# Sorting the tokens of two of four groups by expert in the first expert layer of a macaron block

## The chip, the cores and the metric

The kernel runs on one core of a Trainium2 chip. The metric is the time of one execution on the device in microseconds (us). Five engines work side by side, each through its own list of instructions in order, and wait for each other on semaphores: PE (TensorE, matmuls), DVE (VectorE), ACT (ScalarE), POOL (GpSimd) and SP (which here only issues DMAs).

## What is computed

2048 tokens of width 128 go through an expert layer, an attention layer and the same expert layer once more. Only the first expert layer changes:

```python
x = x + 0.5 * ffn(layernorm(x));  x = x + attn(layernorm(x));  x = x + 0.5 * ffn(layernorm(x))
# ffn(x): a shared expert for all tokens, and the two best of 8 experts for each token
shared = silu(x @ shared_gate.T) * (x @ shared_up.T) @ shared_down.T
scores, indices = top_k(sigmoid(x @ router.T + bias), 2);  scores /= scores.sum()
w = zeros(t, 8); w[token, indices] += scores          # six of eight weights are zero
combined = einsum("tei,eih,te->th", silu(x @ gate[e]) * (x @ up[e]), down[e], w)
return shared + combined
```

## The kernel before

**Tiles and jobs.** The tokens lie in four groups `g` of 512 (four chunks of 128). A job is one expert on one group: before, every expert (0 is the shared one) takes every group, so a layer is 36 jobs, and the unwanted experts of a token are multiplied by a weight of zero. A job has two units, one for each half `ih` of the 256 hidden columns; units are counted `u = 2 * job + ih`. Each float32 product is made of three f16 products (high by high, high by low part, low by high).

**A unit's chain.** PE makes gate and up with six matmuls of 512 columns (`unit`, lines 1250 to 1256). ACT makes `gate_s` (L341), DVE multiplies it with up into `h32` (`hidden`, L848), ACT copies the high part `h_hi` (L351), POOL subtracts to get the low part `h_lo` (L589, `rest_of`). PE then multiplies with the down matrix, 12 matmuls of 128 columns for half a group (`down_half`, L1236), and DVE adds the result to `x` with the token's weight (`add_half`, L837). The lists are written out by hand and staggered: on PE a unit stands with the down half of a job two or one earlier, unit `u` waits for `hidden(u - 2)`, and the down half that stands behind unit 2s waits for the low parts of job s - 2, the one behind unit 2s + 1 for those of job s - 1.

**Experts' weights.** ACT and DVE split an expert's weights into high and low f16 parts (`split_expert`, L291 and L709) once for each expert, between two jobs, while SP loads the next.

**Before and after the jobs.** At the start POOL fills constants, makes the normalization's reciprocal roots (`tokens`, L575 and L577), fills `blocks` (L599 to L607) and only then begins with low parts. DVE finds the two best experts (`route_best`, `route_which`, L786 and L792) and the weights beside jobs 3 to 5. After the last job, `moments`, `centre`, `apply`, `turn`, `high` and `low_part` normalize and transpose each group for the attention, and `prepare` makes its projections. The attention starts (PE, L1526) when all four groups are prepared. The attention and the second expert layer are not changed.

Of the kernel before, what the change touches and what calls it, by code (L numbers as in the profile page):

```python
# [15 lines left out]
ALU = mybir.AluOpType  # L16
# [34 lines left out]
SPF = NG * E  # L51
# [9 lines left out]
C_COS = C_IOTA + ER  # L61
# [4 lines left out]
def constants():  # L66
# [14 lines left out]
    out[:, C_IOTA:C_IOTA + ER] = np.arange(ER)[None, :]  # L81
    for at, f in ((C_COS, np.cos), (C_SIN, np.sin)):
        table = (f(angle).astype(np.float32) / np.float32(XS * WS)).reshape(NC, P, half).transpose(1, 0, 2)
        out[:, at:at + NC * half] = table.reshape(P, NC * half)
# [3 lines left out]
def macaron_kernel(nc, x_in, consts, w_ffn, w_router, router_bias, w_qkvg, w_low, w_slots, w_out, gnorm, out):  # L88
# [3 lines left out]
    with ExitStack() as ctx:  # L92
# [55 lines left out]
        clipped = sb("clipped", [P, 2, 2 * HM])  # L148
        slots = sb("slots", [P, 2, 2 * HM])
        rope_c = sb("rope_c", [P, 2 * D])  # L150
        rope_s = sb("rope_s", [P, 2 * D])
        qk = sb("qk", [P, 2, 2 * D])
        qk_parts = sb("qk_parts", [P, 2 * STACK_AT + 2 * STACK], F16)
        qk_t = sb("qk_t", [P, 2, 2 * H, P], F16)
# [7 lines left out]
        s_masked = sb("s_masked", [P, 2, H, P])  # L162
        slot_inv = sb("slot_inv", [P, 2, 2 * HM])
        slot_ln = sb("slot_ln", [P, 2 * HM])
# [22 lines left out]

        bank = [ctx.enter_context(nc.psum_tensor(f"bank{b}", [P, 512], F32)) for b in range(8)]


        gate_ps, up_ps, down_ps = [bank[0], bank[1]], [bank[2], bank[3]], [bank[4], bank[5]]

# [30 lines left out]
        var_done, shift_done = sem("var_done"), sem("shift_done")  # L223
        stats_done, mv_done, rstd_done, xn_done = sem("stats_done"), sem("mv_done"), sem("rstd_done"), sem("xn_done")
# [21 lines left out]
        def _(sp):  # L246
# [6 lines left out]
            for e in range(1, E):  # L253
# [5 lines left out]
                sp.dma_start(wf[:, e % WF, :], w_ffn[e]).then_inc(experts_loaded[e], 16)  # L259
            for dst, src in ((wqkvg, w_qkvg), (wlow, w_low), (wo, w_out), (gn, gnorm)):  # L260
                sp.dma_start(dst[:, :], src).then_inc(attn_loaded, 16)
# [4 lines left out]

            for g in range(NG):
                sp.wait_ge(added, 2 * (SPF + SPF - NG + g + 1))
# [5 lines left out]
        def _(act):  # L274
# [38 lines left out]
            def high(k, g):  # L313

                act.wait_ge(xt_turned, NG * k + g + 1)
                if k == 1:
                    act.wait_ge(up_done, IH * (NG * (E - 1) + g + 1))
# [16 lines left out]
            def gate_part(f, e, g, first, ih):  # L334

                    s = SPF * f + NG * e + g
# [7 lines left out]
            def hidden_high(f, e, g, first, ih):  # L344

                    s = SPF * f + NG * e + g
# [4 lines left out]
                    act.activation(h_hi[:, g, ih, :], h32[:, ih, :], ACT.Copy).then_inc(hhi_done, 1)  # L351
# [6 lines left out]
            def ffn(f):  # L358
# [4 lines left out]
                else:  # L363
                    for e in range(1, E):
                        for g in range(NG):
                            step(f, e, g, False)
                            if g == 1 and e < E - 1:
                                split_expert(e + 1)
                            if g == 3 and e == E - 4:
                                split_projections()  # L370
                            if g == 3 and e == E - 3:
                                split_slots()

            def prepare(g):

                act.wait_ge(S["low_turned"], g + 1)
                if g == 0:
                    act.wait_ge(ones_set, 2)
# [143 lines left out]
            scores(0)  # L522
            half(0, 0, 3, True, 0)
            half(0, 0, 3, True, 1)
# [3 lines left out]
            high(1, 0)  # L528
            apply(1, 2)
            high(1, 1)  # L530
            apply(1, 3)
            high(1, 2)
            prepare(0)
            high(1, 3)
            for g in range(1, NG):
                prepare(g)
# [30 lines left out]
        def _(pool):  # L567
# [18 lines left out]
            def rest_of(u, g, ih):  # L586

                pool.wait_ge(hhi_done, u + 1)
                nc.gpsimd.tensor_tensor(h_lo[:, g, ih, :], h32[:, ih, :], h_hi[:, g, ih, :],  # L589
                                        ALU.subtract).then_inc(hlo_done, 1)  # L590

# [4 lines left out]
            for zeros in (state[:, :, :], vslot_t[:, :, :, :, :], v_sums[:, :, :, :]):  # L596
                nc.gpsimd.memset(zeros, 0.0)
            tokens(0, 0, NG)
# [11 lines left out]
            for u in range(IH * SPF - 1):  # L610
# [1008 lines left out]
```

## Time and profile before

| | us |
|---|---|
| median of 3 runs (lowest, highest) | 493.26 (493.11, 494.33) |
| profiled execution: its own time | 492.43 |
| profiled execution: span from first to last instruction | 490.5 |
| PE busy in the span | 453.7 |
| DVE, ACT, POOL busy in the span | 347.3, 303.5, 258.4 |

The busy time is summed over the span. Matmuls overlap, so a busy PE can still be idle between two of them for other reasons, and what limits a stretch has to be read in that stretch. The granted clock is the share of full speed that TensorE had.

### The profile page before, as it was taken

The page shows a single profiled execution, that of the slowest core. Times are in us where ns is not written, and L with a number is a line of the kernel's source. Part 1 is how long each engine was busy: PE and PEld are TensorE (multiplying, and loading weights), DVE is VectorE, ACT ScalarE, POOL GpSimd, SP SyncE. Part 2 cuts the span into 40 slices and gives each one's busy share as a digit, 9 for nine tenths or more (in the row PEclk, how much of TensorE's full clock was granted, in tenths as well). Part 3 has the DMA queues.
Part 4 walks back from the last instruction along what each step waited for, and adds up shares of the span by engine and source line. Part 5 has one row for each costly group of instructions (what it writes and reads, how often), then busy time and mean ns, then how long its engine had stood idle before and what let it go on. Part 6 is the DMA issues. An engine that isn't in the chain of part 4 may idle for free. (4 is left out here: it accounts for less than half of the span.)

```text
span 490.5 us, 12179 instructions
## 1 busy us (share of the span) xinstructions
PE 453.7 (92%) x3965; PEld 319.7 (65%) x3965; DVE 347.3 (71%) x1045; ACT 303.5 (62%) x633; POOL 258.4 (53%) x296
## 2 busy tenths in 40 slices
PE   8688999999999698999999999985889999999995
PEld 4355666666566486778888988862556666666664
DVE  5558666666766763799999999975586566656664
ACT  4565666666666486677878787735645555555552
POOL 6535655555556544345455454635355665556552
PEclk9799999999999999999999999988999999999999
DMA  7010111020000000000000000000000000000002
GB/s 240 14 33 2 34 33 32 0 83 0 1 0 0 1 2 1 0 1 3 0 0 0 0 0 0 1 1 1 1 3 0 0 0 0 0 0 0 0 0 86
DMA packets 6844, 7.00 MB, mean 14 GB/s; under 512 B 834, under 2 KB 5314, under 8 KB 6820
## 3 DMA queue, kind: packets, MB, share of 16 engines
q1 hardware_dynamic: 6532, 6.71, 4.4%
q8 instruction: 10, 0.16, 0.1%
q14 instruction: 14, 0.11, 0.1%
q10 hardware_dynamic: 288, 0.01, 0.0%
HBM read 5.67 MB, written 1.05 MB: 14 GB/s over the span
## 5 line engine op out<-in xcount | busy, mean ns | idle before, releaser
L589 POOL TENSOR_TENSOR h_lo<-h,h_hi 128x512 f16<-128x512 f32 x142 | 164.6, 1159 | 129.0 <-ACT h_hi L351 128.9
L848 DVE SCALAR_TENSOR_TENSOR h<-bank,gate_s 128x512 f32<-128x512 f32 x144 | 99.4, 690 | 102.8 <-ACT gate_s L341 95.9
L351 ACT ACTIVATE h_hi<-h 128x512 f16<-128x512 f32 x144 | 90.7, 630 | 122.4 <-DVE h L848 122.4
L1236 PE MATMUL bank<-w_hi,h_hi 128*128 (+1 forms) x576 | 106.0, 221 | 14.3 <-DVE x L837 8.3
L1250 PE MATMUL bank<-xt_hi,w_hi 128*128 128x512 f16 x288 | 110.1, 382 | 6.8 <-DVE xt_lo L767 4.2
L1253 PE MATMUL bank<-xt_hi,w_lo 128*128 128x512 f16 x288 | 110.2, 383 | 0.3 <-DVE w_lo L704 0.3
L1256 PE MATMUL bank<-xt_lo,w_hi 128*128 128x512 f16 x288 | 110.2, 383 | 0.2 <-DVE xt_lo L767 0.2
L1236 PE MATMUL bank<-w_hi,h_lo 128*128 (+1 forms) x576 | 105.7, 221 | 0.0
L1236 PE MATMUL bank<-w_lo,h_hi 128*128 (+1 forms) x576 | 105.6, 221 | 0.0
L837 DVE SCALAR_TENSOR_TENSOR x<-bank,wts,x 128x128 f32<-128x128 f32 x288 | 86.2, 342 | 0.9 <-PE bank L1236 0.7
L341 ACT ACTIVATE gate_s<-bank 128x512 f32<-128x512 f32 x144 | 83.5, 580 | 1.5 <-PE bank L1256 1.5
L1236 PEld LDWEIGHTS bank<-w_hi,h_hi 128*128 128x128 f16 x576 | 56.8, 99 | 36.4 <-issue 8.5
L1236 PEld LDWEIGHTS bank<-w_lo,h_hi 128*128 128x128 f16 x576 | 56.9, 99 | 13.9
L1236 PEld LDWEIGHTS bank<-w_hi,h_lo 128*128 128x128 f16 x576 | 56.9, 99 | 0.0
L1256 PEld LDWEIGHTS bank<-xt_lo,w_hi 128*128 (+1 forms) x288 | 28.4, 99 | 34.3 <-issue 1.1
L1250 PEld LDWEIGHTS bank<-xt_hi,w_hi 128*128 (+1 forms) x288 | 28.3, 98 | 26.1 <-issue 8.2
L1253 PEld LDWEIGHTS bank<-xt_hi,w_lo 128*128 (+1 forms) x288 | 28.3, 98 | 18.3 <-DVE w_lo L704 0.6
L642 POOL TENSOR_TENSOR state<-state_raw,blocks 128x384 f32<-128x384 f32 x15 | 15.5, 1030 | 45.4 <-PE bank L1430 45.4
L409 ACT ACTIVATE qk_t<-bank 96x1024 f16<-96x1024 f16 x16 | 16.3, 1020 | 12.4 <-PE bank L1339 12.4
L1279 PE MATMUL bank<-zero 128*128 128x384 f16 x102 | 21.4, 357 | 1.4 <-POOL zero L592 1.4
L1418 PE MATMUL bank<-p_t,vslot_t 128*128 128x128 f32 x128 | 18.7, 292 | 0.8 <-DVE p_t L1006 0.8
L309 ACT ACTIVATE xn<-x,shift,rstd 128x128 f32<-128x128 f32 x28 | 12.0, 484 | 10.9 <-DVE shift L754 10.9
(160 smaller groups left out, 769.9 us busy)
## 6 DMA issues: line engine op xcount, KB each, us to landing
wf<-in_w_ffn SPq DMA_DIRECT2D x9, 384.0 KB, 3.1
x<-in_x SPq DMA_DIRECT2D x4, 256.0 KB, 4.8
out_dram<-x SPq DMA_DIRECT2D x4, 256.0 KB, 2.3
cst<-in_consts SPq DMA_DIRECT2D x1, 391.0 KB, 7.1
wqkvg<-in_w_qkvg SPq DMA_DIRECT2D x1, 256.0 KB
wslots<-in_w_slots SPq DMA_DIRECT2D x3, 64.0 KB
cst<-in_consts SPq DMA_DIRECT2D x1, 64.0 KB, 2.7
wo<-in_w_out SPq DMA_DIRECT2D x1, 64.0 KB
```

The costliest lines, as they stand in the source:

```text
L341: act.activation(gate_s[:, ih, :], gate_ps[ih][:, :], ACT.Silu, scale=1.0 / (XS * WS)).then_inc(silu_done, 1)
L351: act.activation(h_hi[:, g, ih, :], h32[:, ih, :], ACT.Copy).then_inc(hhi_done, 1)
L409: act.activation(qk_t[0:STACK, p, :, :], qk_t_ps[0:STACK, :].rearrange("p (a t) -> p a t", a=2 * H), ACT.Copy).then_inc(S["qk_t_copied"], 1)
L589: nc.gpsimd.tensor_tensor(h_lo[:, g, ih, :], h32[:, ih, :], h_hi[:, g, ih, :], ALU.subtract).then_inc(hlo_done, 1)
L837: i = nc.vector.scalar_tensor_tensor(x[:, t, :], down_ps[j][:, c % 2 * P:(c % 2 + 1) * P], wts[:, t, e:e + 1] if isinstance(e, int) else w ...
L848: nc.vector.scalar_tensor_tensor(h32[:, ih, :], up_ps[ih][:, :], HS / (XS * WS), gate_s[:, ih, :], ALU.mult, ALU.mult).then_inc(hmul_done, 1)
L1236: i = mm(dst, hp[:, g, ih, c * P:(c + 1) * P], wcols(wp, e, at, D), start=(k == 0), stop=(k == 3 * IH - 1))
L1250: mm(ps[:, :], wcols(w_hi, e, at, P), xt_hi[:, ts], start=True, stop=False)
L1253: mm(ps[:, :], wcols(w_lo, e, at, P), xt_hi[:, ts], start=False, stop=False)
L1256: mm(ps[:, :], wcols(w_hi, e, at, P), xt_lo[:, ts], start=False, stop=True).then_inc(done, 1)
L1279: mm(ps[:, 0:HM + 4 * DK], zero16[:, 0:P], zero16[:, :], start=True, stop=True)
L1418: i = mm(c_ps[:, (2 * a + j) * P:(2 * a + j + 1) * P], vslot_t[:, p, a, j, :], p_t[:, p, a, :], start=True, stop=True)
```

## The change

The shared expert still takes all four groups. Of the eight others, each takes groups 0 and 1 as before (16 dense jobs). The tokens of groups 2 and 3 are instead written, each twice, into a table in DRAM, sorted by expert and padded to 24 tiles of 128 rows; six sorted jobs of four tiles each run those tiles, each tile with the weights of its own expert, whose number PE reads into a register. The results go to DRAM and are gathered back and added. The first layer has 26 jobs in place of 36:

```diff
-SPF = NG * E
+FIRST_SORTED = 2
+CS = (NG - FIRST_SORTED) * GT
+ST = 24
+SJ = ST // GT
+DENSE = 6
+JOBS = ([(0, g) for g in range(NG)] + [(e, g) for e in range(1, DENSE + 1) for g in range(FIRST_SORTED)]
+        + [(None, q) for q in range(SJ)] + [(e, g) for e in range(DENSE + 1, E) for g in range(FIRST_SORTED)])
+J0 = len(JOBS)
+SORTED_AT = NG + DENSE * FIRST_SORTED
+SPLIT_AT = (4, 6, 7, 9, 11, 12, 14)
+LOW_BY_VECTOR = tuple(u for u in range(2 * J0) if 14 <= u < 2 * SORTED_AT and u % 3 == 0 or u >= 2 * (SORTED_AT + SJ))
...
+            sp.wait_ge(scattered, 16 * 2 * CS)
+            for q in range(SJ):
+                rows = sorted_d[q * GT * P:(q + 1) * GT * P, :].rearrange("(t p) r -> p t r", p=P)
+                sp.dma_start(sorted_rows[:, q * GT:(q + 1) * GT, :], rows).then_inc(sorted_loaded[q], 16)
+            for q in range(SJ):
+                sp.wait_ge(added, 2 * (SORTED_AT + q + 1))
+                rows = sorted_y_d[q * GT * P:(q + 1) * GT * P, :].rearrange("(t p) d -> p t d", p=P)
+                sp.dma_start(rows, sorted_y[:, q % 2, :, :]).then_inc(sorted_stored[q], 16)
...
+            for u in range(2, 2 * J0):
+                if 14 <= u < 14 + 2 * CS:
+                    scatter(u - 14)
+                if u not in LOW_BY_VECTOR:
+                    rest_of(u, u // IH % NG, u % IH)
...
+            for n in range(CS):
+                gather(n)
...
+            tokens(1, 0, 2)
+            for n in range(CS, 2 * CS):
+                gather(n)
...
+            def copy_half(q, j):
+
+                s = SORTED_AT + q
+                dve.wait_ge(down_done, 2 * s + j + 1)
+                if q >= 2:
+                    dve.wait_ge(sorted_stored[q - 2], 16)
+                nc.vector.tensor_copy(sorted_y[:, q % 2, 2 * j:2 * j + 2, :],
+                                      down_ps[j][:, 0:2 * P].rearrange("p (t d) -> p t d", d=D)).then_inc(added, 1)
...
+            def read_owners(q):
+
+                if q == 0:
+                    pe.wait_ge(place_step, 12)
+                for i in range(q * GT, (q + 1) * GT):
+                    owners[i] = pe.value_load(owner[0:1, i:i + 1], min_val=0, max_val=ER - 1) + 1
+
+            def sorted_unit(q, ih):
+
+                u = IH * (SORTED_AT + q) + ih
+                pe.wait_ge(hmul_done, u - 1)
+                pe.wait_ge(sorted_copied, q + 1)
+                for at, ps, done in ((ih * P, gate_ps[ih], gate_done), (I + ih * P, up_ps[ih], up_done)):
+                    for t in range(GT):
+                        dst, e = ps[:, t * P:(t + 1) * P], owners[q * GT + t]
+                        mm(dst, wcols(w_hi, e, at, P), sorted_t[:, q % 2, t, 0, :], start=True, stop=False)
+                        mm(dst, wcols(w_lo, e, at, P), sorted_t[:, q % 2, t, 0, :], start=False, stop=False)
+                        i = mm(dst, wcols(w_hi, e, at, P), sorted_t[:, q % 2, t, 1, :], start=False, stop=True)
+                    i.then_inc(done, 1)
...
+                        unit_job(s, 0)
+                        down_job(s - 2, 1)
+                        if s == NG + 1:
+                            rank_members()
+                        if 0 <= s + 1 - SORTED_AT < SJ:
+                            turn_sorted(s + 1 - SORTED_AT)
+                            read_owners(s + 1 - SORTED_AT)
+                        unit_job(s, 1)
+                        down_job(s - 1, 0)
```

Not shown: `rows_high` and `rows_low` (ACT and DVE make the f16 parts of the 1024 tokens' rows), `rank_members` (PE, 16 small matmuls that count the tokens before each token) and nine small `place_...` and three `owner_...` steps on DVE beside units 8 to 15, which make the row of each token and the expert of each tile; `scatter` and `gather` (one indirect DMA of 128 rows from POOL each, 16 of each kind); `turn_sorted` (PE, 8 transposes a job) and `copy_sorted` (ACT); `add_back` (DVE, 16 additions). SP also fills the table with zeros at the start. PE's loop over experts in the first layer is written out.

On POOL at the start of the first layer, before:

```order
L577 TENSOR_TENSOR rstd<-var_e,power 128x4 [waits var_done]
L599 MEMSET blocks 128x384
L602 MEMSET blocks 32x64 [waits blocks_set]
L602 MEMSET blocks 32x64 x3
L607 MEMSET blocks 64x2x32 [waits blocks_set]
L607 MEMSET blocks 64x2x32
L589 TENSOR_TENSOR h_lo<-h,h_hi 128x512 [waits hhi_done,blocks_set]
```

And now, where the first row is the root of the third group:

```order
L659 TENSOR_TENSOR rstd<-var_e,power 128x4 [waits var_done]
L673 TENSOR_TENSOR h_lo<-h,h_hi 128x512 [waits hhi_done] x2
L657 TENSOR_SCALAR var_e<-mv 128x4 [waits rstd_done,mv_done]
L659 TENSOR_TENSOR rstd<-var_e,power 128x4 [waits var_done]
L673 TENSOR_TENSOR h_lo<-h,h_hi 128x512 [waits hhi_done] x3
```

The first two low parts stand ahead of the fourth group's root and of the fills of `blocks`, which have gone to the end of the layer.

On POOL behind the last low part of the first layer, now (before, the roots of all four groups stood there alone; `sorted_y` is the table of results, `arena` the buffer that takes the gathered rows):

```order
L692 DMA arena<-sorted_y,place 128x128 x7
L717 MEMSET vslot_t 128x1024
L717 MEMSET v_sums 128x512
L718 MEMSET blocks 128x384
L657 TENSOR_SCALAR var_e<-mv 128x4 [waits xn_done,rstd_done,mv_done,blocks_set]
L659 TENSOR_TENSOR rstd<-var_e,power 128x4 [waits var_done]
L657 TENSOR_SCALAR var_e<-mv 128x4 [waits rstd_done,mv_done]
L692 DMA arena<-sorted_y,place 128x128 x8
L657 TENSOR_SCALAR var_e<-mv 128x4 [waits rstd_done,mv_done]
```

(with lines left out between.) Eight gathers, the fills and two roots stand ahead of the other eight gathers, and these ahead of the roots of groups 2 and 3.

On PE in a sorted job, now (`arena` is the transposed tile here; the ISA and REGISTER_ALU rows make addresses from the expert's register):

```order
L1502 TENSOR_LOAD owner [waits place_step]
L1502 ISA x2
L1512 ISA [waits sorted_copied,hmul_done,elo_done]
L1512 MATMUL bank<-arena,w_hi 128x128
L1513 REGISTER_ALU
L1513 MATMUL bank<-arena,w_lo 128x128
L1514 MATMUL bank<-arena,w_hi 128x128
L1512 ISA
```

Four such loads stand ahead of a sorted job's second neighbour unit, and every three matmuls of a sorted job have an ISA and a REGISTER_ALU row with them.

## Rows read from the trace of the kernel before

**Rows 1.** Stretches of the span: busy us of each engine, granted clock, DMA

```profile
core 0: us, PE busy (x) PEld busy (x) DVE busy (x) ACT busy (x) POOL busy (x), PEclk, DMA share, GB/s
17.00:27.00 10.00, 5.51 (x53) 3.92 (x54) 3.41 (x9) 3.82 (x8) 6.41 (x12) 0.66 0.01 2
36.00:46.00 10.00, 8.59 (x73) 4.88 (x72) 9.39 (x56) 4.50 (x9) 5.78 (x7) 1.00 0.01 2
46.00:164.60 118.60, 118.21 (x1068) 74.45 (x1066) 80.30 (x200) 72.67 (x129) 68.43 (x60) 1.00 0.06 19
164.60:187.10 22.50, 17.64 (x195) 14.64 (x193) 14.05 (x50) 15.33 (x32) 11.80 (x22) 0.92 0.00 1
```

**Rows 2.** Timelines of PE and DVE: start us, us, instruction, idle before it

```profile
45.20 0.38 PE L1250 MATMUL bank<-xt_hi,w_hi 128*128 128x512 f16 x1
46.49 0.22 PE L1236 MATMUL bank<-w_hi,h_hi 128*128 x1
...
47.16 0.38 PE L1250 MATMUL bank<-xt_hi,w_hi 128*128 128x512 f16 x1
...
163.23 0.38 PE L1250 MATMUL bank<-xt_hi,w_hi 128*128 128x512 f16 x1
...
172.93 0.61 DVE L837 SCALAR_TENSOR_TENSOR x<-bank,wts,x 128x128 f32<-128x128 f32 x2 [0.24 <-PE bank L1236]
...
187.16 0.32 PE L1526 MATMUL bank<-zero 128*128 128x384 f16 x1 [0.78 <-ACT gate_raw L385]
```

**Rows 3.** Timelines of ACT and DVE in the steady jobs

```profile
46.57 0.83 ACT L291 ACTIVATE w_hi<-wf 128x768 f16<-128x768 f32 x1
47.30 0.58 ACT L341 ACTIVATE gate_s<-bank 128x512 f32<-128x512 f32 x1
...
52.49 0.63 ACT L351 ACTIVATE h_hi<-h 128x512 f16<-128x512 f32 x1 [0.86 <-DVE h L848]
53.03 0.58 ACT L341 ACTIVATE gate_s<-bank 128x512 f32<-128x512 f32 x1
...
50.40 0.95 DVE L709 SCALAR_TENSOR_TENSOR w_lo<-wf,w_hi 128x768 f16<-128x768 f32 x1
...
51.78 0.68 DVE L848 SCALAR_TENSOR_TENSOR h<-bank,gate_s 128x512 f32<-128x512 f32 x1
```

**Rows 4.** Timelines of POOL and PE at the start of the layer

```profile
12.46 1.04 POOL L577 TENSOR_TENSOR rstd<-var_e,power 128x4 f32<-128x4 f32 x1
...
19.16 2.27 POOL L589 TENSOR_TENSOR h_lo<-h,h_hi 128x512 f16<-128x512 f32 x2
...
21.49 0.29 PE L1236 MATMUL bank<-w_hi,h_hi 128*128 128x128 f16 x1 [4.59 <-POOL h_lo L589]
...
35.03 0.39 PE L1250 MATMUL bank<-xt_hi,w_hi 128*128 128x512 f16 x1 [1.08 <-DVE h L848]
```

**Rows 5.** Timeline of PE behind a wait, with register instructions between the matmuls

```profile
44.40 0.23 PE L1236 MATMUL bank<-w_hi,h_hi 128*128 x1 [0.46 <-POOL h_lo L589]
...
44.64 0.23 PE L1236 MATMUL bank<-w_hi,h_hi 128*128 x1
...
44.86 0.22 PE L1236 MATMUL bank<-w_hi,h_hi 128*128 x1
```

**Rows 6.** DMA: issue on SP's queue (start us, us); KB each, us to landing

```profile
0.72 0.43 SPq L247 DMA_DIRECT2D x<-in_x  x1
...
wf<-in_w_ffn SPq DMA_DIRECT2D x9, 384.0 KB, 3.1
...
out_dram<-x SPq DMA_DIRECT2D x4, 256.0 KB, 2.3
```

**Rows 7.** Groups of instructions by line: xcount, busy us, mean ns, idle before

```profile
L743 DVE BATCH_NORM_STATS2 stats<-x 128x6 f32<-128x128 f32 x48 | 10.4, 280 | 3.8 <-DMA x<-in_x 3.7
...
L597 POOL MEMSET vslot_t<- 128x1024 f32 x1 | 1.0, 956 | 0.0
...
L829 DVE TENSOR_TENSOR wts<-pick 128x128 f32<-128x128 f32 x2 | 0.6, 282 | 0.0
```

More of the change, by code:

```diff
@@ L861, in step @@
                 for ih in range(IH):
-                    u = IH * (SPF * f + NG * e + g) + ih
-                    if not (e2 is None and g < 2):
-                        add_half(f, e if g >= 2 else e2, (g - 2) % NG, ih)
-                    hidden(f, u, ih, f == 0 and e2 is None and g == 0)
+                    u = IH * (J0 * f + NG * e + g) + ih
+                    add_half(f, e if g >= 2 else e2, (g - 2) % NG, ih)
+                    hidden(f, u, ih, False)
                     for extra in extras[ih]:
@@ L1130, in _ @@
             ffn(0)
+            centre(1, 0)
+            moments(1, 1)
+            centre(1, 1)
             low_part(1, 0)
+            low_part(1, 1)
+            prepare(0)
+            add_back(2)
+            moments(1, 2)
+            prepare(1)
+            centre(1, 2)
+            add_back(3)
+            moments(1, 3)
+            low_part(1, 2)
             centre(1, 3)
-            low_part(1, 1)
-            low_part(1, 2)
-            prepare(0)
+            prepare(2)
             low_part(1, 3)
-            for g in range(1, NG):
-                prepare(g)
+            prepare(3)
             attention(dve, attn_step, before)
@@ L1157, in _ @@
             norm_apply(*out15)
-            first = IH * SPF
+            first = IH * J0
             add_y(*out15)
@@ L1239, in down_half, with down_job @@
                 i.then_inc(down_done, 1)
+            def down_job(s, j):
+                e, g = JOBS[s]
+                pe.wait_ge(hlo_done, 2 * s + 2)
+                if s:
+                    pe.wait_ge(added, 2 * (s - 1) + j + 1)
+                for c in range(2 * j, 2 * j + 2):
+                    dst = down_ps[j][:, c % 2 * P:(c % 2 + 1) * P]
+                    owned = owners[g * GT + c] if e is None else e
+                    k = 0
+                    for ih in range(IH):
+                        at = 2 * I + ih * D
+                        for hp, wp in ((h_hi, w_hi), (h_hi, w_lo), (h_lo, w_hi)):
+                            i = mm(dst, hp[:, s % NG, ih, c * P:(c + 1) * P], wcols(wp, owned, at, D),
+                                   start=(k == 0), stop=(k == 3 * IH - 1))
+                            k += 1
+                i.then_inc(down_done, 1)
@@ new lines, in turn_sorted @@
+            def turn_sorted(q):
+                pe.wait_ge(sorted_loaded[q], 16)
+                pe.wait_ge(ones_set, 3)
+                if q >= 2:
+                    pe.wait_ge(sorted_copied, q - 1)
+                else:
+                    pe.wait_ge(place_step if q else z_done, 6 if q else 1)
+                for t in range(GT):
+                    for b in range(2):
+                        at = (2 * t + b) * P
+                        i = nc.tensor.transpose(sorted_ps[q % 2][:, at:at + P], sorted_rows[:, q * GT + t, b * D:(b + 1) * D], ident16[:, :])
+                i.then_inc(sorted_turned, 1)
@@ L1518, in _ @@
             keep_busy(bank[0], 4)
-            prepare(0)
-            turn(1, 3)
-            for g in range(1, NG):
+            for g in range(2):
+                prepare(g)
+            for g in range(2, NG):
+                turn(1, g)
                 prepare(g)
```

387 lines of the change are left out of this document (288 added, 99 removed).

## The prediction

> **What bounds the kernel now.** I read the page first, then the stretches of the span, then the engines' timelines inside them. In the 118.6 us from 46.0 to 164.6 PE is busy for 118.2 us at full clock [rows 1]: the steady jobs are bound by PE. The timeline shows the price: six matmuls of 512 columns take 45.20 to 46.49, twelve of 128 columns 46.49 to 47.16, so a unit with its down half is 1.96 us and a job 3.93 us [rows 2]. The reader should see what stands close behind. ACT's loop runs from one `gate_s` to the next through DVE's product and back: 0.54 us of `h_hi`, 0.58 of `gate_s`, 0.68 of the product and the hand-offs make some 1.87 us, 0.1 less than PE's 1.96; a weight split puts 0.83 us of ACT and 0.95 us of DVE into it [rows 3]. Two other stretches are bound otherwise. From 16.9 to 21.5 PE waits 4.59 us for POOL's first two low parts, and then runs at a mean granted clock of 0.66 [rows 1, 4], with the lower of its two levels, 1.2 GHz, in part of the stretch. From 36 to 46 DVE is busy for 9.39 of 10 us [rows 1]. And the last unit begins at 163.23, so its matmuls end at 164.6, while the attention begins only at 187.16 [rows 2]: 22.6 us are a chain of small steps.
>
> All after the attention's first matmul is as before, so I work out when that matmul comes. The profiled time of 492.43 us, with a span of 490.5, lies 0.8 us under the median of the runs; the sum is made against it.
>
> **Start.** POOL's root of the third group ends at 13.5; before, the low parts come at 19.16, behind the fourth root and the fills [rows 4]. Now they follow the third root: the second of them waits for its `h_hi` until about 15.6 and ends near 16.8 rather than 21.4. PE's 4.59 us go, and so does the slow clock behind them. The fourth group's root is then a little later, so I count not the whole: unit 8 begins at 30.5 and not at 35.03 [rows 4], 4.5 us earlier. Two f16 copies on ACT (0.54 each, as `h_hi` [rows 3]) take some of it. SP's zeros go out behind the third expert and nobody waits for SP's queue there.
>
> **Units 8 to 15.** DVE has no room here [rows 1]. It gets two 128x512 differences (0.6 each by the pitch of the product [rows 3]), twelve small steps (about 0.2 each, under the 0.28 of a 128x128 one [rows 7]) and, in units 8 to 15, two more weight splits of 0.95 [rows 3]: 1.2 + 2.4 + 1.9 = 5.5 us, of which some 3.8 find idle time later in the stretch. The lead at unit 15 (51.1 before by the 1.96 us grid from 45.20) is 2.8: it begins at 48.3. The 16 small matmuls that rank the tokens lie in PE's idle time there.
>
> **Units 15 to 30.** PE alone takes 16 x 1.96 = 31.4. Four more splits in these units and DVE's every third low part eat the 0.1 us of slack in the loop above; I allow 3.0, so PE comes to the first turn of sorted rows at 82.7. POOL has 1.16 us of low part in two units of three (2.27 for two [rows 4]) and a scatter in each: 3c + 2.3 within 5.9, so a scatter may cost c = 1.19 before POOL binds. No row has a DMA issued by POOL. Below stands SP's issue of 0.43 [rows 6], above POOL's pass over a 128x512 tile, 1.14 [rows 4]. POOL has to build the descriptors itself, so I take 1.0, nearer to the pass.
>
> **The wait for the table.** The last scatter is issued behind the low part of unit 28 and must land (2.3 us, as the write of 256 KB to DRAM), SP is to read the first tiles back (3.1 or a little less, as a load of an expert [rows 6]); PE stands at the turn 4.3 us by then. Turn 0.6, register loads 1.6 (below), and an idle PE comes back at the low clock as it did at 21.5 [rows 1, 4]: 2.0 more on the next unit pair. Sum 8.5 us, none of it under other work. Behind the wait on PE stand unit 31 and all else, so DVE, ACT and POOL starve too.
>
> **The jobs.** A sorted job has 72 matmuls of 128 columns in 24 triples. By columns a triple is 0.167 us [rows 2]. But each has two register rows, and where PE's list ran just behind a wait such a triple took 44.40 to 44.64, the next to 44.86: 0.23 us [rows 5]. In steady jobs this is hidden by 512-column matmuls; a sorted job has none, so I take 0.225: 5.4 us, and 0.5 for eight transposes. Then four register loads. No row has one. Below stand the register rows themselves, 0.06 each (0.23 less 0.167) [rows 5], above another sequencer's 0.43 to start a DMA [rows 6]; I take 0.25, and 0.15 for the two rows behind it: 1.6 a job, in five of the six jobs (the first is in the wait). 6 x 5.9 + 5 x 1.6 = 43.4. The last four dense jobs: 15.1 to the end of the last unit. From the end of the wait with its unit pair (82.7 + 8.5 + 2.0 = 93.2) this gives 151.7 for the last unit's end, where 164.6 was.
>
> The Trainium skill (DMA: Bandwidth & Descriptors, Latency and other measured facts) gives such a register load a floor of about 600 ns; by that the 24 loads would cost an estimated 24 x 0.35 = 8.4 us more than I count, and the change would come out slower, at 498.4. No run shows it yet.
>
> **The end.** Before, 22.6 us. Now the sixth sorted job's result is stored while jobs 24 and 25 run, and gathers can start 5.4 us before the last unit's end (copy on DVE at 8.5 before, landing 3 later). Eight gathers at 1.0: to +2.6. The moved fills, 0.96 + 0.5 + 1.6 [rows 4, 7]: +5.7. The roots of groups 0 and 1 with what DVE does between them (1.4 each, 1.04 of it the root [rows 4], and 1.8): +10.3. Eight more gathers, in front of the roots of 2 and 3: +18.3, landed at +20.6. `add_back` of group 3, eight additions at 0.28: +22.9. Group 3 then needs moments (four at 0.28 [rows 7] and more), root, transposes, projections. The last group needs 13.6 us for that before (173.54 to 187.16 [rows 2]), with three others queued in it; alone 10.0. So +33.0, against 22.6: 10.4 lost. Gathers weigh double here: each 0.1 us of c costs 1.6.
>
> **Sum.** Attention at 151.7 + 33.0 = 184.7 in place of 187.16: -2.5 us, so **490.0**. As differences: start and DVE's stretch -2.8, units 15 to 30 +3.0, wait +8.5, jobs about -21.6, end +10.4.
>
> **Rivals.**
> - *Register loads are dear* (slower). For: nothing covers them, PE's list is empty behind each. At 0.43, 24 x 0.18 = +4.3: 494.3. It turns the sign from 0.25 + 2.5/24 = 0.35 us a load on. Against: the other register rows take 0.06 to 0.09.
> - *POOL is slow at gather and scatter* (slower). At c = 1.5, the scatter phase is 3 x 1.5 + 2.3 = 6.8 against 5.9, +5 over 16 units, and the end +8: 503. It turns the sign at about 1.15. For: a root over 128x4 elements already takes 1.04 [rows 4]. Against: POOL has 40% of its time idle between.
> - *PE's list runs ahead in sorted jobs* (faster). Triples at 0.17, loads at 0.1: -7.9 and -3.6: 478.5. For: it does so at 46.49 to 47.16, and with register rows in the steady loops [rows 2]; against: rows 5.
>
> That the change does nothing can be left out: ten jobs are gone from the lists.
>
> **Chances.** My forecast 0.40 (486 to 494, taking c and load a little to both sides), dear loads 0.24, slow POOL 0.17, list ahead 0.19. The range from 479 to 503 leaves some 0.1 at either end. A measurement of this kernel tells 0.3% (1.5 us) from no change. Faster: the third rival, and 0.28 of the forecast; same: 0.09 of the forecast and 0.04 of the first rival; slower: the rest.
>
> **What would show it.** After: POOL's first low part near 13.6 and no 4.6 us wait on PE behind it; PE idle 4 to 5 us at `turn_sorted` for the DMA at 82 to 88 and a granted clock under 1 there; sorted triples 0.22 to 0.23 apart and gaps of 1.6 us at L1502; dense jobs at 3.93; gathers on POOL some 1 us apart; 33 us from the last unit to L1526 with POOL and then DVE last in the waits. I am wrong if loads or gathers cost twice, or if the sorted jobs run at 4.0 us and the wait for the table is hidden.

## The result: slower by 3.4%

| | us |
|---|---|
| median of 4 runs, changed kernel | 511.59 (508.61 to 513.80) |
| median of 4 runs, kernel before | 493.79 (493.11 to 496.36) |
| ratio | 1.0342, 95% interval 1.0302 to 1.0383 |
| profiled execution, changed: its own time, span | 511.59, 509.7 |

The forecast was 490.0 with a range from 479 to 503. The attention's first matmul, forecast for 184.7, comes at 204.36. The stretches of the changed kernel (columns as in [rows 1]; PEclk is the mean granted clock) show where:

```profile
core 0: us, PE busy (x) PEld busy (x) DVE busy (x) ACT busy (x) POOL busy (x), PEclk, DMA share, GB/s
30.50:54.00 23.50, 20.42 (x163) 13.31 (x164) 20.26 (x95) 11.75 (x20) 9.70 (x8) 0.93 0.06 18
54.00:89.50 35.50, 31.90 (x285) 19.01 (x283) 27.87 (x63) 20.79 (x36) 30.94 (x27) 1.00 0.26 80
89.50:100.50 11.00, 4.36 (x27) 2.50 (x27) 1.84 (x5) 2.41 (x4) 1.34 (x2) 0.72 0.54 149
100.50:149.40 48.90, 37.96 (x462) 34.26 (x461) 15.81 (x32) 20.34 (x32) 13.85 (x12) 0.89 0.07 20
149.40:165.60 16.20, 16.20 (x148) 10.36 (x147) 12.52 (x26) 9.34 (x16) 5.07 (x5) 1.00 0.20 55
165.60:204.30 38.70, 21.94 (x189) 16.05 (x187) 21.21 (x76) 15.22 (x31) 25.05 (x43) 0.78 0.09 23
```

Between 46.0 and 164.6 PE was busy all the time before [rows 1]; now it idles in the sorted jobs (100.5 to 149.4, 38 of 49 us busy) and in the 38.7 us behind the last unit, and in both the granted clock is below 1. PE's timeline at the places that the prediction named:

```profile
30.54 0.39 PE L1574 MATMUL bank<-xt_hi,w_hi 128*128 128x512 f16 x1 [1.95 <-DVE h L1059]
...
40.01 0.39 PE L1537 MATMUL bank<-member,cst 128*128 128x64 f32 x2
40.23 1.68 PE L1540 MATMUL bank<-member,ones 128*128 128x56 f32 x14
41.77 2.24 PE L1544 MATMUL bank<-member,ones 128*128 128x8 f32 x16
43.86 0.59 PE L1574 MATMUL bank<-xt_hi,w_hi 128*128 128x512 f16 x1
...
86.73 0.23 PE L1490 MATMUL bank<-w_hi,h_hi 128*128 128x128 f16 x1 [1.07 <-DVE h_lo L1067]
...
93.86 0.62 PE L1528 MATMUL bank<-ident,arena 128*128 128x128 f16 x8 [4.32 <-DMA arena<-sorted_x]
96.80 0.59 PE L1574 MATMUL bank<-xt_hi,w_hi 128*128 128x512 f16 x1 [2.32 <-issue]
...
119.02 0.61 PE L1528 MATMUL bank<-ident,arena 128*128 128x128 f16 x8
122.02 0.28 PE L1512 MATMUL bank<-arena,w_hi 128*128 128x128 f16 x1 [2.39 <-issue]
...
131.49 0.23 PE L1512 MATMUL bank<-arena,w_hi 128*128 128x128 f16 x1 [2.42 <-issue]
```

Unit 8 begins at 30.54, and the wait for the table is 4.32 us, both as forecast. But rank_members (L1537 to L1544) is 32 instructions, not 16, and holds PE from 40.01 to 43.86; the next unit's matmuls run at 0.59 to 0.63 us, the lower level of the clock, though PE had been busy without a gap since 39.34. From one sorted job to the next (122.02 to 131.49) it is 9.47 us, where 7.5 was forecast. The register loads, counted by line (instruction and count, ns least/median/most):

```profile
L1502 PEldq TENSOR_LOAD <-owner x24: 293/304/554, 93.9 to 140.2; - x24
L1502 PEldq FUSED_REGOPS  x24: 146/148/165, 94.4 to 140.5; - x24
L1502 PEldq SEQ_ASSERT  x24: 18/18/24, 94.7 to 140.7; - x24
```

A load is 0.30 us and the two rows of its check 0.17; with the steps between them, four take 2.5 to 2.8 us from the first load to the last check. PE stands idle 2.32 us behind the first turn, and 1.71, 1.92, 2.39, 2.42 and 2.49 us behind the others. The sorted jobs in stretches, with PE's gaps apart from its work:

```profile
105.20:110.20 5.00, 4.96 (x72) 4.60 (x73) 1.64 (x4) 1.82 (x3) 1.16 (x1) 1.00 0.00 0
...
112.70:119.00 6.30, 6.25 (x72) 5.23 (x73) 2.62 (x5) 2.52 (x5) 1.16 (x1) 1.00 0.00 0
119.00:122.00 3.00, 0.62 (x10) 0.45 (x8) 0.61 (x2) 1.54 (x2) 1.15 (x1) 0.96 0.33 87
122.00:128.40 6.40, 6.38 (x72) 5.90 (x72) 2.21 (x4) 2.23 (x4) 1.15 (x1) 0.75 0.01 4
```

The 72 matmuls between two turns (48 of the units, 24 of the down halves) take 5.0 us in the first row, where the down halves still belong to dense jobs and have no address rows, and 6.3 in the second, where they have them, both at a clock of 1.00. At 0.75, in the last row, they take 6.4: little more. At the end, POOL's and DVE's timelines:

```profile
160.78 1.35 POOL L692 DMA_INDIRECT arena<-sorted_y,place  x1 [8.45 <-DMA sorted_y<-arena]
162.43 0.95 POOL L692 DMA_INDIRECT arena<-sorted_y,place  x1 [0.30 <-issue]
...
171.25 0.98 POOL L717 MEMSET vslot_t<- 128x1024 f32 x1
...
178.91 1.10 POOL L692 DMA_INDIRECT arena<-sorted_y,place  x1 [0.18 <-issue]
...
187.94 0.94 POOL L692 DMA_INDIRECT arena<-sorted_y,place  x1 [0.30 <-issue]
...
190.65 2.31 DVE L1025 SCALAR_TENSOR_TENSOR x<-arena,share,x 128x128 f32<-128x128 f32 x8
```

Most gathers are 0.94 or 0.95 us, and 0.30 more pass until the next one: 1.25 and, with the longer ones, 1.29 in the mean, where 1.0 was taken. `add_back` of group 3 (190.65) starts just behind the landing of the last gather, issued at 187.94 (2.6 us from issue to landing).

### The profile page after: what moved, and what is told of

The parts are those of the page before. It is cut to its first block and busy times, and to the rows that moved or that the text cites. A ratio compares the mean times of both kernels' runs of the same rounds, so it can differ in the third digit from the quotient of the medians.

```text
span 509.7 us, 12131 instructions
## 1 busy us (share of the span) xinstructions
PE 441.9 (87%) x3895; PEld 321.6 (63%) x3895; DVE 343.7 (67%) x1018; ACT 290.1 (57%) x601; POOL 255.6 (50%) x295
## 3 DMA queue, kind: packets, MB, share of 16 engines
q0 software_dynamic: 1024, 2.10, 1.4%
## 5 line engine op out<-in xcount | busy, mean ns | idle before, releaser
L673 POOL TENSOR_TENSOR h_lo<-h,h_hi 128x512 f16<-128x512 f32 x109 | 127.7, 1172 | 135.2 <-ACT h_hi L412 134.9
L1559 PE MATMUL bank<-xt_hi,w_lo 128*128 128x512 f16 x160 | 61.6, 385 | 0.3 <-DVE w_lo L821 0.3
L1562 PE MATMUL bank<-xt_lo,w_hi 128*128 128x512 f16 x160 | 61.7, 385 | 0.2 <-DVE xt_lo L887 0.2
L1472 PE MATMUL bank<-w_hi,h_hi 128*128 (+1 forms) x308 | 55.7, 219 | 3.7 <-DVE x L1048 3.0
L1472 PE MATMUL bank<-w_hi,h_lo 128*128 (+1 forms) x308 | 55.6, 219 | 0.0
L1472 PE MATMUL bank<-w_lo,h_hi 128*128 (+1 forms) x308 | 55.6, 219 | 0.0
L1490 PE MATMUL bank<-w_hi,h_hi 128*128 128x128 f16 (+1 forms) x188 | 36.9, 228 | 8.1 <-DVE x L1048 4.5
L1490 PE MATMUL bank<-w_lo,h_hi 128*128 128x128 f16 (+1 forms) x188 | 36.5, 226 | 0.0
L1490 PE MATMUL bank<-w_hi,h_lo 128*128 128x128 f16 (+1 forms) x188 | 36.4, 225 | 0.0
L1472 PEld LDWEIGHTS bank<-w_lo,h_hi 128*128 128x128 f16 x308 | 30.1, 98 | 7.9
L1512 PE MATMUL bank<-arena,w_hi 128*128 128x128 f16 x96 | 22.6, 246 | 10.9 <-issue 7.3
```

Source lines behind the costliest of these rows:

```text
L1472: i = mm(dst, hp[:, (J0 * f + g) % NG, ih, c * P:(c + 1) * P], wcols(wp, e, at, D), start=(k == 0), stop=(k == 3 * IH - 1))
L1490: i = mm(dst, hp[:, s % NG, ih, c * P:(c + 1) * P], wcols(wp, owned, at, D), start=(k == 0), stop=(k == 3 * IH - 1))
L1512: mm(dst, wcols(w_hi, e, at, P), sorted_t[:, q % 2, t, 0, :], start=True, stop=False)
L1559: mm(ps[:, :], wcols(w_lo, e, at, P), xt_hi[:, ts], start=False, stop=False)
L1562: mm(ps[:, :], wcols(w_hi, e, at, P), xt_lo[:, ts], start=False, stop=True).then_inc(done, 1)
```

## Experiments

The profiled executions of all kernels, read at the same places: PE's first turn of sorted rows, its last down half of the layer, the attention's first matmul, and the span. The ratio is to the kernel before on the same chip.

| kernel | ratio (interval) | turn | last down half | attention | span |
|---|---|---|---|---|---|
| changed | 1.0342 (1.0302 to 1.0383) | 93.86 | 168.62 | 204.36 | 509.7 |
| start alone | 0.9893 (0.9850 to 0.9936) | | | 182.64 | 486.1 |
| constant experts | 0.9861 (0.9794 to 0.9928) | 96.84 | 149.81 | 185.56 | 490.7 |
| loads in one job | 0.9961 (0.9933 to 0.9988) | 94.16 | 149.37 | 185.05 | 490.5 |
| fills early | 1.0321 (1.0276 to 1.0366) | 95.53 | 170.67 | 203.52 | 509.0 |
| one load a job | 1.0187 (1.0133 to 1.0241) | 96.76 | 164.49 | 199.84 | 502.9 |
| rank in f16 | 1.0284 (1.0234 to 1.0334) | 92.55 | 167.96 | 202.97 | 509.6 |
| gathers from SP | 1.0222 (1.0167 to 1.0277) | 95.45 | 170.66 | 201.09 | 504.0 |
| more idle matmuls | 1.0382 (1.0332 to 1.0432) | 94.08 | 169.01 | 206.44 | 513.2 |
| loads without rows | 1.0102 (1.0060 to 1.0145) | 93.56 | 154.34 | 189.33 | 496.0 |
| one load, no check | 1.0129 (1.0087 to 1.0172) | 95.12 | 156.03 | 191.04 | 498.0 |
| scatters from SP | 1.0209 (1.0164 to 1.0254) | 90.39 | 162.58 | 200.17 | 502.5 |
| three cures | 0.9976 (0.9952 to 0.9999) | 92.19 | 152.94 | 185.75 | 489.1 |
| low parts on POOL | 1.0138 (1.0073 to 1.0204) | 87.74 | 159.83 | 196.05 | 501.4 |

### The start alone

In the kernel before, on POOL:

```diff
-            tokens(0, 0, NG)
+            tokens(0, 0, 2)
             nc.gpsimd.memset(blocks[:, :], 0.0).then_inc(S["blocks_set"], 1)
...
-            for u in range(IH * SPF - 1):
+            tokens(0, 2, 3)
+            rest_of(0, 0, 0)
+            rest_of(1, 0, 1)
+            tokens(0, 3, NG)
+            for u in range(2, IH * SPF - 1):
```

> The kernel before with the changed start alone: the first two low parts stand ahead of the fourth group's root, and the fills of blocks stand between the second and the third root, where POOL is idle; nothing else of the change. Theory (the start's 4.5 us at unit 8 are kept where DVE has no extra work): unit 8 begins near 30.5, the attention some 4 us earlier, 488.5 to 490. Rival (DVE, busy 94% from 36 to 46 us, hands the gain back): attention at most 1.5 us earlier, 491.5 or more.

Measured: the attention begins at 182.64 instead of 187.16, 4.5 us earlier, and the ratio is 0.9893. PE's timeline has unit 8 and the attention's first matmul:

```profile
30.29 0.39 PE L1254 MATMUL bank<-xt_hi,w_hi 128*128 128x512 f16 x1 [1.52 <-DVE h L852]
...
182.64 0.32 PE L1530 MATMUL bank<-zero 128*128 128x384 f16 x1 [0.78 <-ACT gate_raw L385]
```

The start's gain of some 4.5 us is real and is kept to the end. It is a version faster than both kernels, so the rest of the change cost some 4.5%.

### Constant experts

```diff
-                    owners[i] = pe.value_load(owner[0:1, i:i + 1], min_val=0, max_val=ER - 1) + 1
+                    owners[i] = 1 + i // 3
```

> The changed kernel without reading the experts' numbers: tile i is run with expert 1 + i // 3, written into the program, so neither register loads nor address rows are on PE (left out: the true expert of each tile). Theory (the 24 loads stand in PE's list at some 0.65 us each, and the idle PE that they make is what slows the clock in the sorted jobs): the six gaps of 2.3 to 3.0 us go and the clock stays at 1.0, a sorted job takes 5.5 to 6, 16 to 20 us gained, near 493. Rival (the jobs are bound by their chain through ACT, DVE and POOL, the loads only fill the wait): 5 us or less gained.

Measured: 52.97 us from the turn to the last down half instead of 74.76, 21.8 less, a little more than the theory said; the chain through the other engines bounds the sorted jobs in two places only, where PE waits 1.34 and 1.27 us for ACT's copy of the turned rows. The turn itself came 3.0 us later: behind the ranking PE stood at the low clock for longer (mean 0.77 from 30 to 60, against 0.94 in the changed kernel).

### Loads in the first sorted job only

```diff
-                    owners[i] = pe.value_load(owner[0:1, i:i + 1], min_val=0, max_val=ER - 1) + 1
+                    owners[i] = owners[i % GT] if q else pe.value_load(owner[0:1, i:i + 1], min_val=0, max_val=ER - 1) + 1
```

> The changed kernel with the four register loads of the first sorted job only, whose registers serve all six jobs (left out: the true experts of jobs two to six); the address rows of every three matmuls stay. Theory (the loads, not the address rows, are dear): within 4 us of the kernel with constant experts, near 495 to 497. Rival (the address rows hold back 128-column matmuls, 0.06 us on each of 48 triples a job): 8 us or more slower than with constants.

Measured: 55.21 us, 2.2 more than with constants. This looked like a proof for the theory and is none: the program also kept the addresses that it had worked out in the first job, so that 16 of the 96 pairs of address rows in the units, and 8 of the 48 in the down halves, were left and not all of them. The run prices loads and rows together.

### Loads without address rows, and one load of four

Three runs tell loads from rows. The first executes all loads and uses none of them:

```diff
-                    owners[i] = pe.value_load(owner[0:1, i:i + 1], min_val=0, max_val=ER - 1) + 1
+                    pe.value_load(owner[0:1, i:i + 1], min_val=0, max_val=ER - 1)
+                    owners[i] = 1 + i // 3
```

> The changed kernel with all 24 register loads executed, but with expert 1 + i // 3 for tile i written into the program, so that the loads stand in PE's list and none of the address rows does (left out: the true expert of each tile). From the first turn of sorted rows to the last unit's down half it was 74.8 us in the changed kernel, 67.7 with one load a job, 53.0 with neither loads nor rows. Theory (144 pairs of address rows cost 0.07 us each where no wide matmul covers them, 10 us in all, the loads the rest): about 65. Rival (the loads' gaps and the clock that falls behind them cost nearly all of it): 70 or more. Second rival (the rows cost most): under 60.

The others load four registers with one instruction, the first with the check of the values' bounds (shown), the second with one argument more that leaves the check out:

```diff
-                for i in range(q * GT, (q + 1) * GT):
-                    owners[i] = pe.value_load(owner[0:1, i:i + 1], min_val=0, max_val=ER - 1) + 1
+                _, four = nc.values_load_multi_w_load_instructions(owner[0:1, q * GT:(q + 1) * GT], (mybir.EngineType.PE,),
+                                                                   min_val=0, max_val=ER - 1)
+                for t in range(GT):
+                    owners[q * GT + t] = four[t] + 1
```

> The changed kernel with one register load of four registers a sorted job in place of four loads of one (the check of the bounds, two register rows for each value, stays); it computes the same. Theory (a load stands in PE's list at some 0.65 us whatever it brings, and the gap behind four of them lets the clock fall): a gap of about 1 us in place of 2.3 to 3.0, the clock at 1.0 in the sorted jobs, 10 to 15 us gained, 497 to 501. Rival (each register is read on its own, or the rows behind the loads are what costs): 4 us or less.

> The changed kernel with one load of four registers a sorted job and without the check of the values' bounds behind it (the values are clamped on DVE before); it computes the same. Theory (the two rows of the check stand in PE's list at 0.16 us for each value, 24 times): 3.5 to 4 us less than with one load and the check, so 63 to 64 us from the first turn to the last unit's down half, and near 500 us in all. Rival (PE waits there for ACT's copy of the turned rows, as the waits say, so the check hides behind it): under 1 us.

Measured, from the turn to the last down half, with the gaps (0.1 us and more) that PE's timeline has in that time:

| on PE | us | PE's gaps | the rest |
|---|---|---|---|
| four loads, check, address rows (changed) | 74.8 | 14.7 | 60.0 |
| one load, check, address rows | 67.7 | 7.4 | 60.4 |
| one load, no check, address rows | 60.9 | 1.5 | 59.4 |
| four loads, check, no address rows | 60.8 | 11.4 | 49.4 |
| neither loads nor rows | 53.0 | 4.1 | 48.9 |

So the address rows lengthen the work itself, by 10.5 us with a cheap load (0.07 for each of 144 triples), and the loads with their check make the gaps. By the whole times the loads alone cost 7.8 us, the rows (with the cheap load) 7.9, and both together 21.8: 6.1 more than their sum.

The granted clock is not where the 6.1 come from, though it is 0.75 in the changed kernel's later jobs. The rest is 60.0 there and 60.4 with one load and the check, where the clock stays at 1.00. A job's 72 matmuls take as long at full clock, in that run and in the one with no check:

```profile
120.30:126.80 6.50, 6.42 (x72) 5.21 (x73) 2.68 (x4) 2.43 (x5) 1.47 (x2) 1.00 0.13 38
```

```profile
121.30:127.70 6.40, 6.37 (x73) 5.25 (x73) 2.42 (x5) 2.94 (x5) 2.31 (x2) 1.00 0.16 44
```

At the low level PE's list gets ahead of the matmuls, and those behind come 0.056 us apart for a while (125.24 to 125.86 in the changed kernel), as if they had no address rows.

The gaps are where the 6.1 lie. With the loads alone those behind the turns are 1.5 to 1.9 us, 9.9 in six turns; with the rows as well they are 1.7 to 2.5, 13.2 in all. Without the rows PE's list is ahead, and the first load begins half a microsecond before the turn (the loads of one turn by line, then PE's timeline):

```profile
L1502 PEldq TENSOR_LOAD <-owner x4: 294/296/306, 114.9 to 116.9; - x4
115.47 0.61 PE L1529 MATMUL bank<-ident,arena 128*128 128x128 f16 x8
117.68 0.22 PE L1513 MATMUL bank<-arena,w_hi 128*128 128x128 f16 x1 [1.60 <-DVE h L1059]
```

In the changed kernel it begins with the turn (at 119.02), and the gap is 2.39:

```profile
L1502 PEldq TENSOR_LOAD <-owner x4: 296/322/464, 119.0 to 121.1; - x4
```

That makes 3.4 us. Another 2.6 are the two waits for ACT's copy in the run with neither, which are gone in the run with rows and lie within the gaps of the loads in the other: each alone looks cheaper by them. Together they are 6.0 of the 6.1.

In the run with one load and no check PE has no gap of 0.1 us in the sorted jobs. The check cost 6.8 us, more than its 24 x 0.17, 5.9 of it as gaps; one load of four registers is 0.33 us:

```profile
L1501 PEldq TENSOR_LOAD <-owner x6: 331/336/527, 95.1 to 127.7; - x6
```

### The ranking in f16

`member`, the ones and the triangle become f16 tiles:

```diff
-        member = sb("member", [P, CS, ER])
+        member = sb("member", [P, CS, ER], F16)
...
-                mm(rank_ps, tri, member[:, :, :].rearrange("p c e -> p (c e)"), start=True, stop=False,
+                mm(rank_ps, tri16[:, :], member[:, :, :].rearrange("p c e -> p (c e)"), start=True, stop=False,
```

> The changed kernel with the counting matmuls in f16 (zeros, ones and a triangle of ones in f16; exact), so 16 instructions where f32 takes 32. Theory (these matmuls, 3.85 us of PE in a row, are what holds PE between units 10 and 11, and the clock falls behind them): 1 to 1.5 us of PE there, no low clock at 43 to 47, PE at the first turn of sorted rows near 86 in place of 89.5, 3 to 4 us gained, and a smaller spread of the times. Rival (DVE's queue is the bound there and PE only waits elsewhere): under 1 us.

Measured: on PE's timeline the 32 instructions are 16, done in 0.41 us, and the matmuls behind them run at full speed:

```profile
40.46 0.19 PE L1543 MATMUL bank<-member,tri 128*128 128x64 f16 x1
40.48 0.32 PE L1546 MATMUL bank<-member,ones 128*128 128x56 f16 x7
40.66 0.34 PE L1550 MATMUL bank<-member,ones 128*128 128x8 f16 x8
40.87 0.38 PE L1580 MATMUL bank<-xt_hi,w_hi 128*128 128x512 f16 x1
```

Unit 15 begins at 50.69 instead of 53.08, so 2.4 us are given back there; by the ratios it is 2.9, with intervals that overlap. The rest of what was lost against the 48.3 of the forecast stays, with DVE busy for 6.27 of the 6.40 us behind the ranking, and PE's waits for DVE's additions in units 8 to 15 grow from 3.0 to 4.5 us, which is the rival's part:

```profile
40.80:47.20 6.40, 5.00 (x49) 2.90 (x46) 6.27 (x16) 2.82 (x6) 2.82 (x3) 1.00 0.21 63
```

Of the spread (506.42 to 511.45, against 508.61 to 513.80) nothing can be said to have shrunk.

### Scatters off POOL, and low parts off DVE

```diff
+            for k in range(2):
+                rows = sorted_d[k * CS * P:(k + 1) * CS * P, :].rearrange("(c p) r -> p c r", p=P)
+                sp.dma_start(rows, token_rows[:, :, :]).then_inc(scattered, 16)
...
-                if 14 <= u < 14 + 2 * CS:
-                    scatter(u - 14)
```

> The changed kernel with the sixteen scatters replaced by two plain stores of the same rows from SP's queue, as soon as the rows' places are known (left out: the sorting; the rows lie in the order of the tokens). Theory (POOL's scatters at 1.28 us hold up the low parts in units 14 to 30, and the last one makes PE wait 4.3 us for the table): PE comes to the first turn some 2 us earlier and does not wait, 6 to 8 us gained, near 504. Rival (DVE is the bound in those units and only the wait goes): 4.5 us.

Measured: the wait for the table is gone, and the stretch from the turn to the last down half is 72.2 instead of 74.8: the unit with its down half behind the turn takes 1.96 us at full clock (92.80 to 94.76) instead of 3.79 at the low one, and the gap ahead of it is 1.80 instead of 2.32. But units 15 to 30 take 33.6 us instead of 34.3: POOL was little of what held them up. PE's waits from 50 to 93 us (us in all, times, longest) say who did:

```profile
PE bank L1494 <- DVE h_lo L1071: 2.7, 3, 1.1
...
PE bank L1494 <- POOL h_lo L679: 0.4, 2, 0.2
```

So DVE's low parts were taken away as well:

```diff
-LOW_BY_VECTOR = tuple(u for u in range(2 * J0) if 14 <= u < 2 * SORTED_AT and u % 3 == 0 or u >= 2 * (SORTED_AT + SJ))
+LOW_BY_VECTOR = tuple(u for u in range(2 * J0) if u >= 2 * (SORTED_AT + SJ))
```

> The kernel with scatters from SP's queue (the sorting left out) and in addition every low part of units 14 to 31 on POOL, none of them on DVE. From unit 15 to unit 30 it was 29.8 us in the kernel before, 34.3 in the changed one, and 33.6 with the scatters alone off POOL. Theory (DVE's every third low part stands behind its product and its additions, and PE waits 1.1 us for it each time): 30 to 30.5 us. Rival (the four weight splits in these units cost it, on ACT and DVE): 33 us or more.

Measured: unit 15 at 54.87, unit 30 at 85.78: 30.9 us, near the 29.8 of before, and these waits are 0.9 us on POOL:

```profile
PE bank L1494 <- POOL h_lo L679: 0.9, 3, 0.3
```

Of the 4.5 us that these units lost, 0.7 were POOL's scatters, 2.7 DVE's low parts, and 1.1 stay, 0.9 of them these waits for POOL. No run took the splits away.

### The end: fills, gathers, idle matmuls

The first eight gathers go behind the fills:

```diff
-            for n in range(CS):
-                gather(n)
             for zeros in (vslot_t[:, :, :, :, :], v_sums[:, :, :, :]):
                 nc.gpsimd.memset(zeros, 0.0)
...
             pool.wait_ge(S["blocks_set"], 3)
+            for n in range(CS):
+                gather(n)
             tokens(1, 0, 2)
```

> The changed kernel with the fills of vslot_t, v_sums and blocks ahead of the gathers, in the 8 us in which POOL waits for the sorted jobs' stores, in place of behind the first eight gathers. Theory (POOL's list bounds the end of the layer): the attention comes 2.9 us earlier, near 508.7. Rival (the end is bound by DVE's additions, by PE at the low clock or by the last store): 1 us or less.

Measured: from the last down half to the attention 32.85 us instead of 35.74, 2.9 less, as the theory said. POOL has them in what was idle time:

```profile
154.32 0.95 POOL L715 MEMSET vslot_t<- 128x1024 f32 x1
...
162.83 1.36 POOL L692 DMA_INDIRECT arena<-sorted_y,place  x1 [5.60 <-DMA sorted_y<-arena]
```

By the ratio it is only 0.2%, and the intervals overlap. This execution came to the turn 1.7 us later, with a mean clock of 0.89 from 30 to 60 (0.94 in the changed kernel). Then the gathers:

```diff
+            for g in range(NG - FIRST_SORTED):
+                for k in range(2):
+                    rows = sorted_y_d[(2 * g + k) * GW:(2 * g + k + 1) * GW, :].rearrange("(c p) d -> p c d", p=P)
+                    sp.dma_start(back_rows[:, k, g * GT:(g + 1) * GT, :], rows).then_inc(gathered[g], 16)
...
-            for n in range(CS):
-                gather(n)
...
-            for n in range(CS, 2 * CS):
-                gather(n)
```

> The changed kernel with the sixteen gathers replaced by four plain loads of the same rows' bytes from SP's queue (left out: the choice of each token's own rows). Theory (POOL's sixteen gathers at 1.28 us each, two ahead of every root that waits for them, make the end of the layer long): the last unit's end to the attention falls from 38.8 to some 28 us, 10 to 12 gained, near 500. Rival (the additions on DVE and the chain of group 3 at the low clock make it): 4 us or less.

Measured: 30.43 us instead of 35.74, between theory and rival. With no gather to wait for, DVE's timeline shows its own order as the next bound: the additions of group 2 stand behind groups 0 and 1, those of group 3 behind these.

```profile
182.19 2.31 DVE L1027 SCALAR_TENSOR_TENSOR x<-arena,share,x 128x128 f32<-128x128 f32 x8
...
187.63 2.31 DVE L1027 SCALAR_TENSOR_TENSOR x<-arena,share,x 128x128 f32<-128x128 f32 x8
```

And the clock:

```diff
-                keep_busy(bank[0], 6)
+                keep_busy(bank[0], 6 if g else 30)
                 turn(1, g)
...
+                keep_busy(bank[6], 8 if g == 3 else 24)
                 turn(1, g)
```

> The changed kernel with more idle matmuls of zeros on PE at the end of the layer, 30 ahead of group 0's transposes, 24 ahead of group 2's and 8 ahead of group 3's, so that PE does not stand idle there. Theory (the granted clock of 0.5 from 190 to 200 lengthens the transposes and projections by some 2 us): the clock stays near 1 in that stretch and the attention comes 1.5 to 2.5 us earlier. Rival (PE's work hides under POOL and DVE there): nothing gained.

Measured: 37.43 us instead of 35.74. The clock is 1.00 from 170 to 190, where it was 0.83, but only 0.77 from 190 to 205, where it was 0.66, and the eight matmuls of zeros ahead of group 3's transposes take 2.29 us of the path at the low clock:

```profile
199.34 2.29 PE L1614 MATMUL bank<-zero 128*128 128x384 f16 x8
201.46 0.60 PE L1439 MATMUL bank<-cst,xn 128*128 128x128 f32 x4
```

Nothing is gained, as the rival said (the ratio is 0.4% higher, with intervals that overlap). What a full clock from 190 on would be worth stays open.

### Three cures together

One load without the check, the ranking in f16 and the fills ahead of the gathers, by the three diffs above.

> The changed kernel with three cures at once, all of which compute the same: one load of four registers without the check, the counting matmuls in f16, and the fills ahead of the gathers. Theory (they act in different stretches, so their gains add up, 11 or more, 3 and 3 us): 494 to 496, about the kernel before. Rival (what one stretch gains is taken back in the next by the granted clock): 500 or more.

Measured: 492.54 us, ratio 0.9976 (0.9952 to 0.9999). The gains add up: the turn is 1.7 us earlier, the stretch to the last down half 60.75 us as with one load and no check, the end 32.81 as with the fills moved. The sorted layer is then about as fast as the dense one, but slower than the dense one with the new start (0.9893).

## Why the prediction was wrong

Its terms against the profiled execution:

| step of the prediction | forecast | measured | miss |
|---|---|---|---|
| unit 8 begins | 30.5 | 30.54 | 0.0 |
| units 8 to 15 | 17.8 | 22.5 | +4.7 |
| unit 15 to the turn | 34.4 | 36.5 | +2.1 |
| the wait for the table | 4.3 | 4.32 | 0.0 |
| turn, loads, one unit with its down half at the low clock | 6.2 | 6.7 | +0.5 |
| six sorted jobs | 43.4 | 50.0 | +6.6 |
| four dense jobs | 15.1 | 15.05 | 0.0 |
| last unit to attention | 33.0 | 38.8 | +5.8 |
| behind it | 303.3 | 305.3 | +2.0 |

**Start, wait and dense jobs** were right, in mechanism and size; the start is shown by the run that has it alone, the wait by the run without POOL's scatters, where it disappears. There the low clock behind it goes too, 1.8 us where 2.0 was charged.

**Units 8 to 15** were wrong in a step: "The 16 small matmuls that rank the tokens lie in PE's idle time there." They are 32 and take 3.85 us with the queue behind them, and the clock falls (0.58 from 43.8 to 47.2). The f16 run gives 2.4 us back; the other half lies where DVE is busy throughout: by these rows its 5.5 us of new work did not find the 3.8 us of idle time that I counted on. No run took that work away.

**Units 15 to the turn**: the mechanism (DVE's low parts and the splits eat the slack) was right for DVE's low parts (2.7 us) and stays unshown for the splits; the allowance of 3.0 was too small. POOL's scatters, at 1.37 us each in the mean with the gap ahead, lie above the 1.19 named as the limit, but cost only 0.7 us here: DVE was slower still.

**The sorted jobs** hold the largest miss. The forecast of 7.5 us a job holds for one of them only (105.24 to 112.75), by luck: its down halves still belong to dense jobs and have no address rows, so its matmuls take 5.0 us and not 5.4, while its gap is 1.9 and not 1.6. From the third on a job is 9.3 to 9.5. Two terms of the sum were too small:

- The loads, "I take 0.25, and 0.15 for the two rows behind it": a load with its check takes 0.30 + 0.17 and about 0.2 of steps between. The five gaps behind the turns are 10.9 us, where 5 x 1.6 = 8.0 was counted.
- The triples with address rows, "so I take 0.225": the 144 triples of the six jobs take 36.0 us, 0.25 each, where 32.4 was counted. Within a run of triples they come 0.235 to 0.24 apart, and longer steps lie between.

The granted clock falls in the later jobs as well, and no row of the sum had that, but the runs above show it to cost next to nothing there. The fast rival, a list that runs ahead, came true only where there are no address rows, or for a moment behind a low clock.

The Trainium skill (DMA: Bandwidth & Descriptors, Latency and other measured facts) gives a register load a floor of about 600 ns. Here the instruction takes 0.30, and the measurement decides. From one checked load to the next it is some 0.67. The page's sign, a slower kernel, came out right, but the loads' gaps are not the 8.4 us above the count that its figure would make: they are 2.9 behind five turns and 0.7 behind the first.

**The end**: the mechanism was right (POOL's list, then DVE's additions of group 3), the gather was mis-sized: about 1.0 us as an instruction (1.01 in the mean), 1.25 to 1.29 as a step of POOL's list. Sixteen times 0.28 is 4.5 of the 5.8; I priced the instruction and forgot what passes between two of a kind. The other 1.3 stay open.

**Behind the attention's start** nothing was changed, and the spans of the kernels differ there from 302.3 to 307.0 us. The stretch from 140 to 160 us behind the attention's first matmul, in the changed kernel and then in the kernel before:

```profile
344.36:364.36 20.00, 15.34 (x71) 9.22 (x72) 11.04 (x45) 9.03 (x20) 8.92 (x11) 0.76 0.00 1
```

```profile
327.16:347.16 20.00, 14.46 (x89) 8.29 (x90) 12.33 (x48) 10.06 (x22) 10.10 (x12) 0.91 0.00 0
```

Where the second expert layer begins the clock is low for a shorter or a longer time, and fewer matmuls get done. What decides that is open; no run was made on it.

The two slow rivals, dear register loads and a slow POOL, had been priced as alternatives, 4.3 and 13 us. Both came true in part and at once, and a third loss, the ranking and DVE's work around it (4.7 us), stood in no rival.

## What to carry to other kernels

Price an instruction that is not hidden by the step from one to the next of its kind, not by its own row, and count instructions in the list after lowering: f32 doubles a matmul, a checked register load has two rows behind it, an address from a register two more for each triple. Where small instructions replace wide matmuls on PE, ask whether PE's list still runs ahead: address rows that a wide matmul hides cost their full time beside narrow ones, and a load that began under earlier matmuls then begins only when they are done. Do not lay a loss to a low clock before a run at full clock has been set beside it. And try the harmless part of a change alone first: here it was worth 1.1%, and the large part had to earn that back before it could gain anything.

## What the runs showed of the hardware

- Four registers come in one load of 0.33 us, where one takes 0.30; with the check of their values taken away as well, PE has no gap of 0.1 us behind the turn.
- 32 f32 matmuls of 8 to 64 columns took 3.85 us, the 16 f16 ones 0.41. Behind the first the clock was at its lower level (0.58 in the mean from 43.8 to 47.2), though PE had been busy since 39.34; behind the second it was at 1.00.
- Two address rows for each triple of 128-column matmuls lengthened 144 triples by 10.5 us, 0.07 each. The 72 matmuls between two turns took 6.4 and 6.5 us at a mean clock of 0.75, and 6.3 to 6.5 at 1.00.
- Indirect DMAs of 128 rows on POOL take 0.94 us at least (scatters 1.16 in the mean, gathers 1.01), with 0.30 us ahead of one that follows another, and 0.17 ahead of one that follows a vector operation.
